# A carry added by TensorE, and eight-word rows of packed places, in a graph network with experts on one core

**Trace summary.** One profiled execution on the slowest core, in us unless ns is written; L12 is line 12 of the kernel. 1 busy time (PEld: TensorE's weight loads), 2 busy tenths in 40 slices (PEclk: granted clock), 3 DMA queues, 4 the chain that ended last, 5 costly groups with the idle time before them and its releaser, 6 DMA issues. The chain is left out here.

```text
span 1621.5 us, 31105 instructions
## 1 busy us (share of the span) xinstructions
PE 1253.8 (77%) x9151; PEld 1130.3 (70%) x9153; DVE 1140.7 (70%) x2074; ACT 875.4 (54%) x1933; POOL 211.7 (13%) x199
## 2 busy tenths in 40 slices
PE   4466676666749999999999999999474999999200
PEld 1456666665638888888888888888472899999200
DVE  8788888888838665766555756666555788989337
ACT  2567777777635555655555645555221666666102
POOL 1300000000000000000000000000251444443470
PEclk9788888888779999999999999999755899999655
DMA  2187777777686666666666666666141795343652
GB/s 94 48 202 176 175 184 175 179 174 171 166 252 201 184 184 185 186 174 187 186 182 187 184 175 184 186 186 186 30 159 36 242 278 173 102 109 99 196 157 71
DMA packets 228741, 267.64 MB, mean 165 GB/s; under 512 B 16053, under 2 KB 172348, under 8 KB 228582
## 3 DMA queue, kind: packets, MB, share of 16 engines
q1 hardware_dynamic: 205392, 234.01, 52.4%
q0 software_dynamic: 6624, 16.90, 4.0%
q10 hardware_dynamic: 16640, 15.73, 3.1%
HBM read 175.51 MB, written 91.07 MB: 164 GB/s over the span
## 5 line engine op out<-in xcount | busy, mean ns | idle before, releaser
L865 PE MATMUL ps_rows<-h_both,a_high 128*128 (+1 forms) x1875 | 506.1, 398 | 28.2 <-DVE a_low L745 22.9
L745 DVE TENSOR_TENSOR a_low<-a_raw,a_high 128x640 fp32r<-128x640 f32 x375 | 305.8, 823 | 235.1 <-ACT a_high L675 232.1
L675 ACT ACTIVATE a_high<-a_raw 128x640 fp32r<-128x640 f32 x375 | 274.6, 740 | 293.4 <-PE ps_rows L868 279.9
L865 PEld LDWEIGHTS ps_rows<-h_both,a_high 128*128 128x128 f32 x1875 | 330.4, 191 | 85.9 <-issue 23.3
L868 PEld LDWEIGHTS ps_rows<-h_both,a_low 128*128 128x128 f32 x1875 | 276.0, 191 | 32.9
L868 PE MATMUL ps_rows<-h_both,a_low 128*128 (+1 forms) x1875 | 284.6, 283 | 0.0
L558 PE MATMUL ps_w<-lo_hot,key_w 128*128 128x160 bf16 x2736 | 257.6, 263 | 32.1 <-DVE key_w L479 29.9
L558 PEld LDWEIGHTS ps_w<-lo_hot,key_w 128*128 128x128 bf16 x2736 | 243.1, 111 | 36.5 <-issue 35.2
L444 ACT ACTIVATE win<-ps_w 128x480 f32<-128x480 f32 x304 | 147.2, 566 | 70.7 <-PE ps_w L558 60.4
L479 DVE TENSOR_TENSOR key_w<-key_hot,tab_marks 128x1536 bf16<-128x1536 bf16 (+1 forms) x228 | 178.4, 817 | 0.0
L433 ACT ACTIVATE key_w<-key_hot,third_b 128x128 bf16<-128x128 bf16 x456 | 144.5, 426 | 43.9 <-DVE key_hot L470 42.4
(11 more groups left out here) (225 smaller groups left out, 1576.0 us busy)
## 6 DMA issues: line engine op xcount, KB each, us to landing
a_raw<-a_rows SPq DMA_DIRECT2D x375, 320.0 KB, 3.2
a_rows<-win SPq DMA_DIRECT2D x228, 240.0 KB, 3.6
w_raw<-in_L_ffn_w SPq DMA_DIRECT2D x32, 512.0 KB
a_rows<-win SPq DMA_DIRECT2D x76, 180.0 KB
results_sorted<-y_t ACTq DMA_DIRECT2D x40, 256.0 KB
b_t<-in_L_ffn_b ACTq DMA_DIRECT2D x40, 128.0 KB
hf<-in_x SPq DMA_DIRECT2D x1, 3072.0 KB
x<-in_x SPq DMA_DIRECT2D x1, 3072.0 KB
```

The source lines that it names most:

```text
L675: a.activation(a_high[:, u, :], a_raw[:, u, :], ACT.Copy).then_inc(high_split, 1)
L745: v.tensor_tensor(a_low[:, u, :], a_raw[:, u, :], a_high[:, u, :].bitcast(F32), ALU.subtract).then_inc(low_split, 1)
L865: nc.tensor.matmul(ps[:, banks[w][r], :], a_high[:, u, r * P:(r + 1) * P], both, start=first, stop=False, skip_group_check=True)
```

**Starting point.**

| what | us |
|---|---|
| median of 3 runs | 1624.53 (1620.40 to 1626.33) |
| the profiled execution | 1623.2 |
| its span | 1621.5 |
| TensorE busy / weight load | 1253.8 (77%) / 1130.3 (70%) |
| VectorE busy | 1140.7 (70%) |
| ScalarE busy | 875.4 (54%) |
| GpSimd busy | 211.7 (13%) |

**Computes.**

```python
def _l2_normalize(h): ...
def _spmm(vals, row, col, h, n_nodes):
    msgs = vals[:, None] * h[col]
    return jax.ops.segment_sum(msgs, row, num_segments=n_nodes, indices_are_sorted=True)

h = x; acc = x                      # x: (3125, 256), layer-normalised
for _ in range(3):
    h = _l2_normalize(_spmm(edge_weight, src, dst, h, 3125))   # 50000 edges
    acc = acc + h
x = x + acc / 4
...                                 # then a top-2-of-16 expert layer with a layer norm
```

**Change tried.** The carry is no longer an addition of VectorE in SBUF: TensorE adds it in PSUM, as the last matmul of a batch, by an identity matrix in float32 with 160 columns of the previous buffer as the moving operand; it waits for that buffer's evacuation. The flag is gone: each buffer of `win` has a strip of 160 zero columns behind its twelve windows, and a batch that shares nothing points there. So that unused windows hold zeros, a bank is cleared in all its 512 columns. The places and the slot are fields of eleven bits, two to a word, seven words in a row of eight for each batch; TensorE loads one row a batch and takes the fields apart by shifts and masks. The store waits for the evacuation.

```diff
 # phase_tables, VectorE
-            first = tile_of[:].rearrange("p (b j) -> p b j", j=B)
-            v.memset(tab.same[:, 0:1], 0.0)
-            v.tensor_tensor(tab.same[:, 1:s.NB], first[:, 1:s.NB, 0], first[:, 0:s.NB - 1, B - 1], ALU.subtract)
...
-            link(v.tensor_scalar(moved[:], moved[:], float(B - 1), float(s.LO), ALU.min, ALU.mult))
-            v.tensor_copy(tab.slot[:], moved[:])
+            link(v.memset(fields[:], 0.0))
+            v.tensor_scalar(fields[:, :, B], moved[:], float(B), float(s.LO), ALU.min, ALU.mult)
...
-            link(v.scalar_tensor_tensor(bank[:], slot[:], float(s.LO), bank[:], ALU.mult, ALU.add))
-            link(v.tensor_copy(tab.place[:], bank[:]))
+            link(v.scalar_tensor_tensor(fields[:, :, 0:B], slot[:].rearrange("p (b j) -> p b j", j=B), float(s.LO),
+                                        bank[:].rearrange("p (b j) -> p b j", j=B), ALU.mult, ALU.add))
+            v.scalar_tensor_tensor(tab.place[:], fields[:, :, 1::2], float(s.FIELD), fields[:, :, 0::2],
+                                   ALU.mult, ALU.add)
 # phase_build
-        win = sb("win", [P, RING, B * LO])
+        win = sb("win", [P, RING, (B + 1) * LO])
...
 # SyncE, store(b, i)
-                sp.wait_ge(carried, b + 1)
+                sp.wait_ge(evacuated, b + 1)
 # GpSimd
-            g.memset(win[:, RING - 1, :], 0.0).then_inc(tabs, 1)
+            g.memset(win[:, :, B * LO:(B + 1) * LO], 0.0).then_inc(tabs, 1)
+            g.memset(ones[:], 1.0).then_inc(tabs, 1)
+            pool.wait_ge(tabs, 4)
+            g.affine_select(out=ident[:], in_=ones[:], pattern=[[1, P]], compare_op=ALU.is_equal,
+                            fill=0.0, base=0, channel_multiplier=-1).then_inc(tabs, 1)
 # ScalarE, evacuate(b, i)
-                    act.wait_ge(carried, b - 2)
...
-                act.wait_ge(tabs, 3)
 # VectorE: same(), slots_of() and carry() are gone, with the waits for tabs
+            def run(b, i):
                 u = i % 2
                 one_hots(b, u)
+                for k in range(3):
+                    weigh(b, u, k)
+
+            batches(dve, run)
 # TensorE, multiply(b, i)
-            pe.wait_ge(tabs, 3)
-            for bank in range(2 * BANKS):
-                mm(ps_w[...], none[:, 0:P], none[:, :], start=True, stop=True, skip_group_check=True)
+            pe.wait_ge(tabs, 5)
...
-                if u == 0:
-                    both = slice(b * B, (b + 2) * B) if isinstance(b, int) else bass.DynSlice(b * B, 2 * B)
-                    places[:] = nc.values_load_multi_w_load_instructions(tab.place[0:1, both], ...)[1]
                 for bank in range(BANKS):
-                    mm(ps_w[:, u, bank * 512:bank * 512 + 2], none[:, 0:P], none[:, 0:2],
+                    mm(ps_w[:, u, bank * 512:(bank + 1) * 512], none[:, 0:P], none[:, :],
                        start=True, stop=False, skip_group_check=True)
+                words = nc.values_load_multi_w_load_instructions(
+                    tab.place[0:1, one(b), :].rearrange("p b w -> p (b w)"), engines=[mybir.EngineType.PE], ...)[1]
+
+                def field(j, top):
+                    value = words[j // 2] >> 11 if j % 2 else words[j // 2] & (s.FIELD - 1)
+                    return nc.s_assert_within(value, min_val=0, max_val=top, ...)
+
+                places = [field(j, (BANKS - 1) * 512 + (PER - 1) * LO) for j in range(B)]
+                slot = field(B, B * LO)
                 pe.wait_ge(hot_ready, (b + 1) * 4)
                 pe.wait_ge(third_ready, (b + 1) * BY_ACT)
                 for j in range(B):
                     for k in range(3):
-                        ins = mm(ps_w[:, u, bass.DynSlice(places[u * B + j], LO)], ...)
+                        ins = mm(ps_w[:, u, bass.DynSlice(places[j], LO)], ...)
+                if late(b, 1):
+                    pe.wait_ge(evacuated, b)
+                    ins = mm(ps_w[:, u, bass.DynSlice(places[0], LO)], ident[:, :],
+                             win[:, (i - 1) % RING, bass.DynSlice(slot, LO)],
+                             start=False, stop=False, skip_group_check=True)
                 ins.then_inc(multiplied, 1)
```

More of the change, by code:

```diff
@@ L49, in __init__ @@
         self.BATCH = 4 * self.PER_BANK
+        self.ROW = 8
+        self.FIELD = 2048
         steps = self.T + self.W - 1
@@ L126, in phase_tables @@
         moved = sb("moved", [1, s.NB])
+        fields = sb("fields", [1, s.NB, 2 * s.ROW])
         stats = sb("stats", [P, CH, 6])
@@ L406, in store @@
                     sp.dma_start(a_dram[bass.DynSlice(base, B), part, :].rearrange("i p l -> p i l"),
-                                 win[part, i, :].rearrange("p (i l) -> p i l", l=LO)).then_inc(stored[n], 16)
+                                 win[part, i, 0:B * LO].rearrange("p (i l) -> p i l", l=LO)).then_inc(stored[n], 16)
             sp.wait_ge(padded, 16)
@@ L533, in _ @@
             mm = nc.tensor.matmul
-            pe.wait_ge(tabs, 3)
-            for bank in range(2 * BANKS):
-                mm(ps_w[:, bank // BANKS, bank % BANKS * 512:(bank % BANKS + 1) * 512], none[:, 0:P], none[:, :],
-                   start=True, stop=True, skip_group_check=True)
-            places = []
+            pe.wait_ge(tabs, 5)
             def multiply(b, i):
@@ L544, in multiply @@
                     pe.wait_ge(evacuated, b - 1)
-                if u == 0:
-                    both = slice(b * B, (b + 2) * B) if isinstance(b, int) else bass.DynSlice(b * B, 2 * B)
-                    places[:] = nc.values_load_multi_w_load_instructions(
-                        tab.place[0:1, both], engines=[mybir.EngineType.PE], min_val=0,
-                        max_val=(BANKS - 1) * 512 + (PER - 1) * LO,
-                        skip_runtime_bounds_check_because="a place is made of a slot below B, whatever the edges are")[1]
                 for bank in range(BANKS):
-                    mm(ps_w[:, u, bank * 512:bank * 512 + 2], none[:, 0:P], none[:, 0:2],
+                    mm(ps_w[:, u, bank * 512:(bank + 1) * 512], none[:, 0:P], none[:, :],
                        start=True, stop=False, skip_group_check=True)
+                words = nc.values_load_multi_w_load_instructions(
+                    tab.place[0:1, one(b), :].rearrange("p b w -> p (b w)"), engines=[mybir.EngineType.PE], min_val=0,
+                    max_val=s.FIELD ** 2 - 1,
+                    skip_runtime_bounds_check_because="two fields of eleven bits each")[1]
+                def field(j, top):
+                    value = words[j // 2] >> 11 if j % 2 else words[j // 2] & (s.FIELD - 1)
+                    return nc.s_assert_within(value, min_val=0, max_val=top,
+                                              skip_runtime_bounds_check_because="made of a slot up to B")
+                places = [field(j, (BANKS - 1) * 512 + (PER - 1) * LO) for j in range(B)]
+                slot = field(B, B * LO)
                 pe.wait_ge(hot_ready, (b + 1) * 4)
@@ L557, in multiply @@
                     for k in range(3):
-                        ins = mm(ps_w[:, u, bass.DynSlice(places[u * B + j], LO)], key_w[:, u, k, j // 2, :, j % 2],
+                        ins = mm(ps_w[:, u, bass.DynSlice(places[j], LO)], key_w[:, u, k, j // 2, :, j % 2],
                                  lo_hot[:, u, j // 2, :, j % 2],
                                  start=False, stop=False, skip_group_check=True)
+                if late(b, 1):
[3 more added lines that the diff above has]
+                             start=False, stop=False, skip_group_check=True)
                 ins.then_inc(multiplied, 1)
@@ L1692, in __init__ @@
         self.marks = sb("tab_marks", [P, 5, s.STEPS], BF16)
-        self.same = sb("tab_same", [P, s.NB])
-        self.place = sb("tab_place", [1, s.STEPS], I32)
-        self.slot = sb("tab_slot", [1, s.NB], I32)
+        self.place = sb("tab_place", [1, s.NB, s.ROW], I32)
         self.base = sb("tab_base", [1, s.NB], I32)
```

5 lines of the change are left out of this document (2 added, 3 removed).

**Outcome.** The edit saved 2.9% of the run time.

The changed kernel takes 1575.78 us in the median (1571.95 to 1582.16, 9 runs) against 1623.75 us for the kernel before (1619.55 to 1629.67, 10 runs): a ratio of 0.9708, with a 95% interval of 0.9689 to 0.9727, or 48.0 us less. The profiled execution took 1579.4 us, its span 1577.3.

A forecast was written before the change was run, and what follows sets the result against it. Register loads on TensorE and VectorE held batches at 5.14 us; afterwards the stores bind. Heads from 73.1, 75 x 4.6 = 345 us, 8.3 behind: stage ends 42.0 us earlier, 1582 us; forecast 1572 to 1590, whole range 1553 to 1617.

The forecast's parts named there:

- the first and the last step of the sum: Staircase build: first store's head 1.1 us earlier, at 73.1, by a shorter GpSimd memset; stage's end 8.3 us behind last head.
- The middle: Staircase build, first to last store's head: 75 x 4.6 = 345 us, where heads were 5.14 us apart.
- The stores bind at 4.6: SyncE's queue in the staircase build: base load and four issues, 4.58 us a batch, counted at 4.6, end last.
- TensorE's queue, "1.12 + 0.6 + 1.5 + 0.6 = 3.8 us": TensorE's round a batch: eight-word load 1.12, fields 0.6, matmuls with address operations 1.5, clearing and carry's wait and issue 0.6.
- without it the 4.1 to 4.2 us of the others would decide: Without the stores' bound covering TensorE's gains, the other engines' rounds of 4.1 to 4.2 us would set the pace.
- VectorE 4.13, the array 4.1: Rounds a batch: VectorE from 4.50 to 4.13 us without flag copy and addition; TensorE's array work 4.1 us.
- the stretches of 3 us: TensorE's idle stretches before slow matmuls go, as batches clear during a shorter load; the 36 count 2.74 us, not 4.07.
- The new wait: TensorE's carry addition waits for ScalarE's evacuation; closed round about 2.5 us a batch, below the others.
- The first: Rival: TensorE's queue binds as eight words cost 2.30 us; round 4.98, gain 13 us, 1610; chance 0.19.
- The second, slower: Rival: TensorE's load stays 3.36 us each batch, queue's round 6.04, 1690 us; decides from 2.46 us load; chance 0.09.
- The third: Rival: stores run faster once fed evenly, other engines bind at 4.2 us; 72 us less, 1551; chance 0.11.
- The fourth, nothing measurable: Rival: rounds couple, TensorE's added clearing and waiting eats what the loads gave back; 1616 to 1632 us; chance 0.09.

The follow-up runs named there:

- e2: Changed kernel with TensorE loading its row only for even batches, odd ones reusing the words; 1577.34 us, ratio 0.9721.
- h1: Changed kernel with SyncE loading eight bases at a time and TensorE loading its row only every second batch; 1574.08 us, ratio 0.9693.
- f2: Changed kernel without the packing: one field to a word, rows of sixteen words, so in effect the carry's move alone; 1601.62 us, ratio 0.9868.
- e1: Changed kernel storing only two of four partition parts, the rest zero-filled once beforehand; 1642.5 us including that long fill, 4.61 us a batch.
- e3: Changed kernel with half the stores and TensorE's load only every second batch; 1613.4 us including the zero fill, 4.21 us a batch.
- h2: Changed kernel with eight bases a load for SyncE and TensorE loading only the seven used words, without the padding word; 1633.66 us, ratio 1.0073.
- f1: Kernel before with only the packed rows of eight words, one load a batch, the carry staying on VectorE; 1623.81 us, ratio 1.0011.
- e5: Changed kernel with the clearing of two columns a bank instead of 512; 1574.74 us, ratio 0.972.
- k1: Changed kernel with eight bases a load for SyncE and TensorE loading only four words a batch, used twice; 1580.04 us, ratio 0.9731.
- e4: Changed kernel with SyncE loading the bases of eight batches in one register load, 10 loads instead of 76; 1571.49 us, ratio 0.9699.

**Why the prediction was right, and where not.**

**The time**, 1582 against 1575.8, and the sign were right. So were the first and the last step of the sum: 1.1 us at the beginning (73.2 measured for 73.1), 8.3 us behind the last head. The middle was 75 x 4.6 and came out as 75 x 4.51; that difference is the 6 us.

**The stores bind at 4.6** was right as a size, and e2 shows them at 4.58 by themselves, with the base load that the prediction counts in ("its load and four issues"). By h1's 4.06 us between loads of bases, some half a microsecond of that is the base load and what hangs on it, an estimate from these two runs. That the stores alone bind was wrong, and the failed step is the next one.

**TensorE's queue, "1.12 + 0.6 + 1.5 + 0.6 = 3.8 us"**, measured 4.51. Two terms of the sum were too small. The load is 1.49 us and not 1.12: a third of the 24 words' duration was taken, but eight words cost 0.44 of it here (1.46 of 3.36 in the medians) and 0.37 in the quiet stretch. The 36 and what stands around them were taken as 1.5 + 0.6 = 2.1 us; they are 0.45 us from the load's end to the first of the 36 and 1.95 us from there to the next load (f2, which takes no fields apart), 2.40 together. One reason is that the earlier trace rows span the starts of twelve register operations, eleven twelfths of the issue and without the last step's matmuls. The fields held: 2.57 - 1.95 = 0.62 us for 0.6. As a consequence "without it the 4.1 to 4.2 us of the others would decide" was wrong: with half the stores the stage ran at 4.61 (e1), and 4.21 came only with TensorE relieved as well (e3). That the forecast of the time held with a queue mis-sized by 0.7 us is in part luck: the queue came out just at the stores' round, and a load of 2.38 us made it the only bound (h2).

**VectorE 4.13, the array 4.1.** e3's 4.21 and h1's 4.14 between loads of bases bear out VectorE. The array was busy 233.0 us in 270, 233.0/59.9 batches = 3.89 us a batch: the clearing was 1.03 us as taken, the carry 0.47 with its latency for 0.3, and some of it overlaps. The clock came to 1.00 and the 36 to 2.75 us in every batch, as the step said that lets the stretches of 3 us go; the longest idle time of TensorE before the 36 is 1.2 us now, where it was 4.0 ahead of the clearing. The granted clock of the unedited carry with packing (f1, idle up to 3.8 us) was 0.86 with the array busy 181 us of 270, that of e5, with 195 us but idle times of at most 2.0, 0.98. In these runs the low clock goes with the long idle times and not with the clearing's share of the work.

**The new wait** of the carry for the evacuation costs nothing here: in the rows shown the evacuation ends at 193.64 + 1.96 = 195.6, and the carry runs at 197.74.

**The rivals.** The first (TensorE's queue at 4.98 by a load of 2.30) had the right engine and the wrong price: the queue does bind, with 1.49, at 4.51. It took the 2.30 us from VectorE's four words; TensorE's four took 0.80 in k1. VectorE's rows of four begin two words off a multiple of four and k1's do not; whether that or the engine makes them dear, no run here tells. The second, slower, asked for a load of 2.46 us to decide; as the rest of the round is 3.02 us and not 2.7, it decides at 5.14 - 3.02 = 2.1 already, and h2 with 2.38 us is on its side at 1.0073. It did not come about because eight words are cheap: the margin to it was 0.6 us a batch, half of what the prediction had (2.46 - 1.12 = 1.34). The 200 ns a register of the Trainium skill (Runtime: NRT & Kernel Launch, Instruction fetch mechanics), by which the estimate was 1.6 us, come close to the 1.49 us of the stage, 186 ns a word; the measurement goes another way at seven words, 2.38/7 = 340 ns, and in the quiet stretch, 0.60/8 = 76 ns. The third (stores faster when fed) had more of a point than the time shows: the stores took 4.51 us against 4.58 in the changed kernel, but 4.06 in h1 between loads of bases, so the base load in each batch is what seems to keep them from 4.2. The 435 GB/s that the Trainium skill (DMA: Bandwidth & Descriptors, Where 436 GB/s comes from) has for the ports lie far above the 225 of that stretch, at a DMA share of 0.90. The fourth, nothing measurable, is what the packing alone does (f1, 1.0011).

**Where the expected rest went.** None of the variants beat the changed kernel by what the intervals can tell: e4, the fastest median, is at 0.9699 (0.9669 to 0.9729) beside 0.9708. In e2 the stores, with a base load in each batch, still took 4.58 us, in e4 TensorE's queue was still there, and in h1 and k1, where both were relieved, the load of eight bases stood in one piece ahead of every eighth batch.

**What to carry to other kernels.**

Work out every queue's round with each of its parts from rows of its own, and call a bound single only if the next one is clearly shorter; two rounds of equal length hide each other, and only an experiment that relieves both shows what comes third. Count what an engine's queue issues (register loads, register operations, the issue of each matmul) like work of the engine: here the array was busy 86% of the time, and its queue had no gap at all. Look at the distances of batches one by one before a mean is called a bound: in h1 the mean of 4.46 us stands for seven batches whose stores are 4.06 us apart and an eighth at some 7.1. Of two changes made together, try each alone: here one gained 1.3%, the other nothing, and both 2.9%.

**What the runs showed of the hardware that was not expected.**

- A register load of seven words is dearer than one of eight: 1.06 against 0.60 us in a quiet stretch, 2.40 against 1.46 in the stage. One padding word is worth 62 us here.
- The same load takes some 2.4 times as long within the stage as ahead of it (eight words 0.60 and 1.46, sixteen 1.11 and 2.72 us). It goes with the stores' transfers during the load. In e3 the load at 240.0 us took 0.59 us and the one at 248.5 us 2.15; these are the windows of the two, with VectorE busy throughout both and the DMA queues moving 11 and 185 GB/s:

```profile
239.99:240.58 0.59, 0.59 (x11) 0.59 (x9) 0.59 (x2) 0.59 (x4) 0.00 (x0) 1.00 0.04 11
248.49:250.64 2.15, 1.73 (x14) 0.96 (x11) 2.15 (x4) 2.09 (x7) 0.00 (x0) 1.00 0.89 185
```

  The 1.56 us of e1, at 111 GB/s from 160 us on, fit this: its stores come in bursts, and all but two of its loads there ran at 169 to 189 GB/s, and the two others, at 80 and 94, took 0.59 and 0.65 us. In which way the transfers slow a load was not found.
- The stage's stores run at 225 GB/s between loads of bases (h1, 188 to 216 us), at 205 with a base load in each batch (changed kernel), and at 208 in the mean with the pause ahead of every eighth batch (h1).
